# A one-tile loop, tables filled by ScalarE, and node degrees from one product per window

### Which function is being tuned?

```python
row = concatenate([src, arange(n)]); col = concatenate([dst, arange(n)])
deg = segment_sum(ones_like(row), row, n)      # per source node, self loop included
dinv = rsqrt(deg); norm = dinv[row] * dinv[col]
h = relu(segment_sum((h @ W)[col] * norm[:, None], row, n) + b)   # three times
x = x + (h @ Wfc + bfc)
... # layernorm, gate, experts (left alone by the change)
```

### What was edited?

VectorE's loop body holds one tile and runs 25 times; the registers of the last window are copied so that the next tile's can be loaded into the same set, and the double buffer of keys is reached by an offset in the register (`side`). The table `iota_keys` and the fields `low_of`, `key_of` are written by ScalarE, not by GpSimd and VectorE, and the iotas that VectorE waits for are moved ahead of GpSimd's identity. The degrees are summed from the evicted stage: one product per window with a fixed weight of eight columns and 391 moving columns; the [8, 391] sums get the 1 of the self loop, go to DRAM, come back as 25 rows of 128 and are transposed.

```diff
             pool.memset(ident[:, :], 0.0).then_inc(pool_step, 1)
+            pool.iota(win_lo, ...); pool.iota(win_hi, ...)
+            pool.iota(tile_no[:, 0:4], ...); pool.iota(tile_no[:, 4:8], ...)
+            pool.iota(iota_row, [[1, WPT * P]], ...)
             pool.wait_ge(pool_step, 1)
             pool.affine_select(out=ident[:, :], ...
...
-            pool.iota(iota_keys, [[1, WPT * P], [0, KEYS]], ...
+            pool.iota(side, [[0, (NT + 1) // 2], [XT, 2], [0, WPT]], ...
...
-            dve.wait_ge(consts_set, 9)
+            dve.wait_ge(consts_set, 4)
...
-            dve.wait_ge(turned, 1)
-            dve.tensor_copy(low_of, prep_ps[:, 0, :]).then_inc(ranges_set, 1)
-            dve.wait_ge(turned, 2)
-            dve.tensor_copy(key_of, prep_ps[:, 1, :]).then_inc(ranges_set, 1)
+            dve.wait_ge(consts_set, 6)
+            dve.tensor_reduce(quarter_of, ident16[:, :].rearrange("p (l q) -> p q l", q=SQ), AX.X,
+                              ALU.max).then_inc(ranges_set, 1)
...
-            load_ranges(0, 0)
-            with dve.Fori(0, NT // 2) as pair:
-                for b in range(2):
-                    destinations(pair * 2 + b, b, False)
-            destinations(NT - 1, 0, True)
+            load_ranges(0)
+            with dve.Fori(0, NT) as d:
+                for q in range(WPT - 1):
+                    block(d, q, range_regs[2 * q], range_regs[2 * q + 1])
+                dve.reg_mov(last_n, range_regs[2 * WPT - 2])
+                dve.reg_mov(last_first, range_regs[2 * WPT - 1])
+                statistics(d)
+                load_ranges(d + 1)
+                block(d, WPT - 1, last_n, last_first)
...
             dve.wait_ge(deg_added, 1)
-            dve.tensor_copy(deg[:, :], deg_ps[:, 0:NT]).then_inc(roots_set, 1)
+            dve.tensor_scalar(deg_rows[0:SQ, :], deg_ps[0:SQ, 0:SC], 1.0, None, ALU.add).then_inc(deg_added, 1)
+            dve.wait_ge(deg_added, 3)
+            dve.tensor_copy(deg[:, :], deg_ps[:, SC + 1:SC + 1 + NT]).then_inc(roots_set, 1)
...
+            act.wait_ge(consts_set, 5)
+            act.activation(iota_keys, iota_row.rearrange("p (c o) -> p c o", o=1).to_broadcast([P, WPT * P, KEYS]),
+                           ACT.Copy).then_inc(row_set, 1)
+            act.wait_ge(turned, 2)
+            act.activation(key_of, prep_ps[:, 1, :], ACT.Copy).then_inc(fields_set, 1)
...
-            def degrees(d, q):
-
-                row = AT[:, d, :] if isinstance(d, int) else AT[:, bass.ds(d, 1), :].rearrange("p a n -> p (a n)")
-                for s in range(q * NT // WPT, (q + 1) * NT // WPT):
-                    mm = pe.matmul(deg_ps[:, s:s + 1], row[:, s * P:(s + 1) * P], one16[:, 0:1], start=False,
-                                   stop=False, skip_group_check=True)
-                return mm
+            def degrees(q, first, last):
+
+                return pe.matmul(deg_ps[0:SQ, 0:SC], quarter_of, stage[:, q % STAGE, 0:SC], start=first, stop=last,
+                                 skip_group_check=True)
```

More of the change, by code:

```diff
@@ L130, in build @@
         t["hid_parts"] = [over_work(f"hid_{name}", n * FM * CE, [FM, CE]) for n, name in enumerate(("hi", "lo"))]
+        t["deg_dram"] = nc.dram_tensor("deg_dram", (NP,), F32).ap()
         t["h_dram"] = nc.dram_tensor("h_dram", (H // P, P, NT, P), F32).ap()
@@ L198, in area @@
             words[0] += n
-            assert words[0] <= 13312
+            assert words[0] <= 14336
             return work[:, words[0] - n:words[0]]
@@ L206, in adjacency @@
         iota_keys = area(WPT * P * KEYS // 2).bitcast(F16).rearrange("p (c g) -> p c g", g=KEYS)
-        near_keys = area(2 * XT * KEYS // 2).bitcast(F16).rearrange("p (b t g) -> p b t g", b=2, g=KEYS)
-        iota_row = area(200).bitcast(F16)
-        low_of, key_of = area(ET), area(ET)
+        near_keys = area(2 * XT * KEYS // 2).bitcast(F16).rearrange("p (t g) -> p t g", g=KEYS)
+        iota_row = area(WPT * P // 2).bitcast(F16)
+        low_of, key_of = area(2 * XT), area(ET)
         stage = area(STAGE * 200).bitcast(F16).rearrange("p (r c) -> p r c", r=STAGE)
@@ L236, in adjacency @@
         key_base = sb("key_base", [P, NT], F32)
-        one16 = sb("one16", [P, 2], F16)
-        zero16 = sb("zero16", [P, 32], F16)
+        side = area((NT + 1) * WPT)
+        quarter_of = area(SQ // 2).bitcast(F16)
+        deg_rows, deg_cols, ones_row = area(SC), area(P), area(NP - SQ * SC)
+        deg_dram = t["deg_dram"]
         deg = sb("deg", [P, NT], F32)
@@ L254, in adjacency @@
         keys_near, hots_ready = sem("keys_near"), sem("hots_ready")
+        row_set, fields_set = sem("row_set"), sem("fields_set")
         more_ready = [sem(f"more_ready_{g}") for g in range(MORE)]
@@ L275, in _ @@
             sp.dma_start(x_tile, io["x"][0:P, :]).then_inc(x_in, 16)
-            sp.wait_ge(consts_set, 12)
+            sp.wait_ge(consts_set, 11)
             for d in range(NT):
@@ L285, in _ @@
                                  stage[:, q, 0:SC]).then_inc(rows_landed[q], 16)
+            sp.dma_start(deg_dram[SQ * SC:NP].rearrange("(o n) -> o n", o=1), ones_row[0:1, :]).then_inc(edges_in, 16)
+            sp.wait_ge(deg_added, 2)
+            sp.dma_start(deg_dram[0:SQ * SC].rearrange("(q s) -> q s", s=SC), deg_rows[0:SQ, :]).then_inc(edges_in, 16)
+            sp.wait_ge(edges_in, 128)
+            sp.dma_start(deg_cols[0:NT, :], deg_dram.rearrange("(t p) -> t p", p=P)).then_inc(edges_in, 16)
         @block.gpsimd
@@ L291, in _ @@
             pool.memset(ident[:, :], 0.0).then_inc(pool_step, 1)
[L292 to L296, removed]
             pool.iota(win_lo, [[P, NW]], base=0, channel_multiplier=0,
@@ L305, in _ @@
                       allow_small_or_imprecise_dtypes=True).then_inc(consts_set, 1)
-            pool.iota(iota_row, [[1, 400]], base=0, channel_multiplier=0,
+            pool.iota(iota_row, [[1, WPT * P]], base=0, channel_multiplier=0,
                       allow_small_or_imprecise_dtypes=True).then_inc(consts_set, 1)
+            pool.wait_ge(pool_step, 1)
+            pool.affine_select(out=ident[:, :], in_=ident[:, :], compare_op=ALU.not_equal, fill=1.0, base=0,
+                               pattern=[[-1, P]], channel_multiplier=1).then_inc(pool_step, 1)
+            pool.wait_ge(pool_step, 2)
+            pool.tensor_copy(ident16[:, :], ident[:, :]).then_inc(consts_set, 1)
             pool.memset(ranges[:, NW:NW + WPT, :], 1).then_inc(consts_set, 1)
-            pool.memset(one16[:, :], 1.0).then_inc(consts_set, 1)
-            pool.memset(zero16[:, :], 0.0).then_inc(consts_set, 1)
+            pool.memset(ones_row, 1.0).then_inc(consts_set, 1)
             pool.iota(key_base[:, :], [[-WPT * P, NT]], base=0, channel_multiplier=0,
                       allow_small_or_imprecise_dtypes=True).then_inc(consts_set, 1)
-            pool.iota(iota_keys, [[1, WPT * P], [0, KEYS]], base=0, channel_multiplier=0,
+            pool.iota(side, [[0, (NT + 1) // 2], [XT, 2], [0, WPT]], base=0, channel_multiplier=0,
                       allow_small_or_imprecise_dtypes=True).then_inc(consts_set, 1)
@@ L316, in _ @@
             pool.partition_all_reduce(reach_all, reach_1, P, RMAX).then_inc(reach_set, 1)
-            pool.wait_ge(ranges_set, 4)
+            pool.wait_ge(ranges_set, 3)
+            pool.wait_ge(fields_set, 2)
             pool.memset(AT[:, :, SQ * SC:NP], 0.0).then_inc(consts_set, 1)
-            pool.wait_ge(consts_set, 12)
+            pool.wait_ge(consts_set, 11)
             for d in range(NT):
@@ L370, in _ @@
                               ALU.logical_shift_right).then_inc(ranges_set, 1)
-            dve.tensor_scalar(ranges[:, 0:NW, 1], lo_f, float(XT - KEYS), None, ALU.min).then_inc(ranges_set, 1)
-            dve.wait_ge(ranges_set, 4)
-            dve.wait_ge(consts_set, 11)
+            dve.wait_ge(consts_set, 10)
+            dve.scalar_tensor_tensor(out=ranges[:, 0:NW, 1], in0=lo_f, scalar=float(XT - KEYS), in1=side[:, 0:NW],
+                                     op0=ALU.min, op1=ALU.add).then_inc(ranges_set, 1)
+            dve.wait_ge(ranges_set, 3)
+            dve.wait_ge(fields_set, 2)
+            dve.wait_ge(row_set, 1)
             more = dve.alloc_register("dve_more")
             tile = dve.alloc_register("dve_edge_tile")
-            range_regs = [[dve.alloc_register(f"dve_range_{b}_{n}") for n in range(2 * WPT)] for b in range(2)]
+            range_regs = [dve.alloc_register(f"dve_range_{n}") for n in range(2 * WPT)]
+            last_n, last_first = dve.alloc_register("dve_last_n"), dve.alloc_register("dve_last_first")
             dve.reg_mov(more, 0)
@@ L381, in wide, with narrow, load_ranges @@
                 return dve.tensor_scalar(hots[:, 0:SC], iota_row[:, 0:SC], low_of[:, bass.ds(t, 1)], None, ALU.is_equal)
-            def narrow(hots, b, q, t, count):
+            def narrow(hots, q, t, count):
                 return dve.tensor_tensor(hots, iota_keys[:, q * P:(q + 1) * P, 0:count],
```

(48 more changed lines are left out.)

### What did one profiled run look like?

One profiled execution on the slowest core, in us unless ns is written; L12 is line 12 of the kernel. 1 busy time (PEld: TensorE's weight loads), 2 busy tenths in 40 slices (PEclk: granted clock), 3 DMA queues, 4 the chain that ended last, 5 costly groups with the idle time before them and its releaser, 6 DMA issues. The chain is left out here.

```text
span 1594.5 us, 25000 instructions
## 1 busy us (share of the span) xinstructions
PE 1380.8 (87%) x7750; PEld 884.3 (55%) x7751; DVE 709.5 (44%) x1978; ACT 405.9 (25%) x684; POOL 206.3 (13%) x233
## 2 busy tenths in 40 slices
PE   1767556566899999999999999999997998699996
PEld 0233333333455575555556865555555887589896
DVE  7988667687510261101002430110102777477674
ACT  1123343344100250101002420110102333064452
POOL 3000000000000120000002400000003332324341
PEclk9987786777899999999999999999998999599998
DMA  0112343444302362201114631210216542134441
GB/s 14 28 45 57 74 84 72 74 77 83 87 16 74 98 196 83 81 0 41 47 63 122 176 112 41 82 41 0 84 50 205 156 125 99 56 121 157 142 150 40
DMA packets 131635, 133.63 MB, mean 84 GB/s; under 512 B 11782, under 2 KB 123490, under 8 KB 130347
## 3 DMA queue, kind: packets, MB, share of 16 engines
q1 hardware_dynamic: 127403, 123.65, 27.6%
q0 software_dynamic: 4096, 8.56, 1.7%
HBM read 69.05 MB, written 46.57 MB: 73 GB/s over the span
## 5 line engine op out<-in xcount | busy, mean ns | idle before, releaser
L1096 PE MATMUL banks<-AT,work 128*128 (+2 forms) x2254 | 430.5, 352 | 0.0
L494 PE MATMUL win_ps<-work 128*128 128x391 f16 x776 | 223.1, 416 | 147.5 <-DVE work L381 135.3
L1096 PEld LDWEIGHTS banks<-AT,work 128*128 (+1 forms) x2254 | 219.2, 97 | 210.1
L804 DVE TENSOR_SCALAR work<-banks,scale 128x446 f32<-128x446 f32 x30 | 20.5, 682 | 478.3 <-PE banks L1102 356.3
L381 DVE TENSOR_SCALAR work<-work 128x391 f16<-128x391 f16 x776 | 207.0, 321 | 0.1
L1113 PE MATMUL banks<-AT,work 128*128 128x446 f16 (+1 forms) x1050 | 199.0, 352 | 0.0
L494 PEld LDWEIGHTS win_ps<-work 128*128 128x128 f16 x776 | 74.0, 119 | 220.4 <-DVE work L381 163.6
L925 ACT ACTIVATE work<-banks,scale 128x447 f32<-128x447 f32 (+1 forms) x40 | 25.3, 632 | 523.5 <-PE banks L1102 371.7
L469 ACT ACTIVATE work<-win_ps 128x391 f16<-128x391 f32 x200 | 96.1, 498 | 234.2 <-PE win_ps L494 232.7
L1113 PEld LDWEIGHTS banks<-AT,work 128*128 128x128 f16 x1050 | 102.1, 97 | 96.4
L774 POOL TENSOR_TENSOR agg_lo<-work,agg_hi 128x512 fp32r<-128x512 f32 (+3 forms) x75 | 80.9, 1080 | 537.6 <-ACT agg_hi L942 530.3
(11 more groups left out here) (209 smaller groups left out, 1622.5 us busy)
## 6 DMA issues: line engine op xcount, KB each, us to landing
AT<-work SPq DMA_DIRECT2D x200, 97.8 KB, 3.3
AT<-in_L_ffn_w SPq DMA_DIRECT2D x16, 1024.0 KB, 5.9
h_dram<-work SPq DMA_DIRECT2D x48, 256.0 KB, 2.6
work<-agg_dram SPq DMA_DIRECT2D x24, 512.0 KB, 4.1
agg_dram<-work SPq DMA_DIRECT2D x40, 223.0 KB, 2.7
work<-h_dram SPq DMA_DIRECT2D x8, 1088.0 KB
agg_dram<-work SPq DMA_DIRECT2D x30, 223.5 KB, 2.9
rows_dram<-AT SPq DMA_DIRECT2D x24, 256.0 KB
```

The costliest lines, as they stand in the source:

```text
L494: return pe.matmul(win_ps[:, q % WBUF, 0:SC], dst_hot, src_hot[:, 0:SC], start=first, stop=last, skip_group_check=True)
L1096: pe.matmul(banks[:, c, 0:CS[c + 1] - CS[c]], parts[n % 2][:, part, bass.ds(d, 1), :].rearrange("p a f -> p (a f)"), AT[:, bass.ds(d, 1), ...
```

### How long did it take before?

| what | value |
|---|---|
| median of 3 runs | 1596.85 us |
| profiled execution, its time / its span | 1596.38 us / 1594.5 us |
| granted TensorE clock, mean over the span | 0.929 of full speed |
| first window's blocks on VectorE (L385) start at | 34.25 us |
| last eviction of a window (L469) starts at | 397.27 us |
| busy in 200 to 250 us: TensorE, VectorE, ScalarE | 30.22, 35.32, 20.95 us of 50 |
| granted clock in 200 to 250 us | 0.76 |
| L494 matmul, 391 columns, x776 | 416 ns each |
| L504 weight loads for the degrees, x625 | 112 ns each |
| L313 table iota on GpSimd, 4096 elements, starts 11.36 us | 8.67 us |

### What did the forecast say?

The prediction took the first 405 us to wait for VectorE's blocks, with idle at its loop's jump. Its terms, -50 + 5 - 9 + 2 = -52 us, gave 1545 us, 8 times in 10 between 1528 and 1574 us.

### Faster or slower?

The edit saved 4.3% of the run time.

The changed kernel takes 1528.08 us, the median of 4 runs (1522.92 to 1532.49), against 1597.42 us before (4 runs): ratio 0.957, 95% interval 0.953 to 0.960. The profiled execution is the slowest of the four, 1532.49 us with a span of 1530.6 us, 63.9 us less than the span before. The rest of this part divides those 63.9 us; the other 5.4 us of the medians' 69.3 lie in the spread of the runs.

A forecast was written before the change was run, and what follows sets the result against it.

The forecast's parts named there:

- The loop, -50 us: VectorE's window loop: a one-tile body jumps back at little cost, each tile goes like the 10.0 us one; about 50 us less.
- Given back in the loop, +5 us: Window loop: 25 jumps instead of 12, and a 391-column product per window instead of three short ones, cost 5 us.
- The start, -9 us: Before the first window: GpSimd's iota beside L352 goes to ScalarE, constants come about 1 us sooner; 9 us less.
- The tail, +2 us: After the windows: two small transfers in a row replace the degrees' wait for the last diagonal; 2 us more.
- The way to the other side: VectorE's loop: one-tile body still refetched, every tile 15.2 us, 13 more stalls of about 5 us; near 1650 us; slower: chance 0.12.

### Why was the prediction right, and where its terms were off?

The prediction was 1545 us within 1528 to 1574 us. 1528.08 us lies inside by 0.08 us, and the four runs spread from 1522.92 to 1532.49 us: that it fell inside is luck. The direction and the main mechanism aren't. Its main reason is what the runs show: **before the change VectorE ran a loop of two tiles in one body of 479 instructions and stood still for about 4 us at each of 11 jumps back to its head, while instructions were fetched again; the one-tile body of 241 instructions jumps back at nearly no cost.** With the two-tile loop put back alone the kernel took 1581.03 us, 53 of the 69.3 us gained, and the instruction packets went from 8 back to 78. With 96 instructions added to the one-tile body that are never run, the kernel took 1659.27 us: 5.5 us for each of 24 jumps back.

- *The loop, -50 us.* Right: idle of VectorE that no wait explains was 49.8 us from 60 to 400 us before, and 7.9 us after in the whole stage, and from about 180 us on the tiles go at 10.2 us where I had said 10.0.
- *Given back in the loop, +5 us.* This term failed in one half. I reasoned that 25 jumps cost more than 12 (they are 24 and 11, as the last run of a body doesn't jump back) and that a product of 391 columns costs more than three short ones. The idle time left at the jumps, 7.9 us less the 2.01 us ahead of the first window, is 5.9 us in 21 pieces of 0.28 us on average. But VectorE's waits for TensorE over the window stage didn't rise, they fell from 27.7 to 17.4 us, which the sum lacks. Most of that fall came with the loop: with the two-tile loop put back they were 24.2 us. The new product does take TensorE more time in sum (71.3 us busy for 200 of them), but between VectorE's blocks TensorE has that time: with the degrees summed as before and the rest as changed, the window stretch was 309.2 us against 309.3 us. The window stage lost 53.7 us, not 45.
- *The start, -9 us.* Right: 10.07 us. GpSimd's table iota held VectorE's first comparison, by its length: 8.82 us beside an iota of 8.67 us, 0.46 us for the next comparison of the same shape in the same kernel, and 0.60 us for the first one once ScalarE writes the table. The comparison also starts 2.03 us sooner (9.37 us instead of 11.40 us), where I had said about 1. No run moved the table back alone. The Trainium skill, "SBUF — State Buffer", section "SBUF: two separate sides", says that certain VectorE operations and GpSimd's operations share a port pair as an exclusive lock: the one that starts first holds it for its whole instruction, and the other waits. The trace agrees: the iota started at 11.36 us, the comparison at 11.40 us, and their lengths are 8.67 and 8.82 us.
- *The tail, +2 us.* Too dear: +0.49 us. The way over DRAM ends at 338.87 us, only 1.4 us after the last diagonal of AT (337.02 to 337.44 us), which had held the degrees before.
- *The way to the other side* was that the one-tile body too would be fetched at every jump, with an end near 1650 us. It didn't happen, but it was near: with 99 instructions more in the body (the 96, a comparison and a jump with what belongs to them) the kernel stood at 1659.27 us.

The sum by spans is -53.7 - 10.1 + 0.5 - 0.6 = -63.9 us. The prediction's -52 us lacks 8.7 us in the loop, 1.1 in the start, 1.5 in the tail and 0.6 behind it. The median shows 5.4 us more gain than the span, as the profiled execution was the slowest of four.

The Trainium skill, "Runtime: NRT & Kernel Launch", section "Instruction fetch mechanics", tells of a window of two pages with 256 instructions each, and of a fetch when a taken branch leaves it. The stall at the jump and the packets of instructions agree. By these figures, and this is an estimate, a body of 241 instructions lies over two pages at most, one of 479 over two or three, and one of 340 over two or three, depending on where it starts. The body of 340 paid 5.5 us at each jump back; on how many pages it lay no run shows, and moving the body wasn't tried. What was measured holds for this place in this program: 241 instructions nearly free, 340 not.

What the degree products gave stays open within the runs' spread: 1531.91 us without them, 1528.08 us with them, ranges that overlap, and the same window stretch in the traces.

### What carries over to other kernels?

Idle time on an engine that no wait explains, always at the head of a loop, is worth a look at the instruction queue in the same stretch: here packets there meant that the body was fetched again at each jump back. Unrolling a loop twice to save registers or double a buffer can then cost more than it gives; put the buffer's choice into an address register and keep the body short, and count it in the built program. Adding instructions that never run shows how near such a stall the loop stands; with them comes a jump forward, whose part isn't separated here.

### What did the runs show of the hardware that was not expected?

- Instructions that are never run can cost 131 us. Behind an always-taken branch, 96 of them took a kernel of 1528 us to 1659 us, 230 of them to 1724 us.
- The cost of the jump back isn't one number and doesn't follow the body's length alone: idle times of 0.28 us on average with a body of 241 instructions, 4.8 us lost per jump with 479, 5.5 us with 340 of which 96 are jumped over, and 8.2 us where a jump over 230 instructions stands just ahead of the jump back.
- TensorE, whose one-tile loop starts after a gap of 1.65 us, shows the lower of its two clock levels behind that gap. Its granted clock was 1.00 from 208 to 211 us, 0.50 from 212 to 215 us, behind the gap that ends at 211.81 us, and 1.00 again from 216 to 220 us. Three products took 1.14 to 1.17 us at the lower level (1.2 GHz) and 0.69 us at the higher one (2.4 GHz). The granted clock over 200 to 250 us rose from 0.76 to 0.83 with the long pauses gone.
